# Latent projection: products with rounded weights first, by pairs of channel blocks; one copy later; six dummy pairs

### What is the reference?

```python
x = x + layernorm(attention(layernorm(x)))     # x: 4 x 256 x 512, float32, causal, 32 query heads, 8 groups
x = x + layernorm(ffn(layernorm(x)))           # shared MLP + top 2 of 16 experts

# the part that the change touches, inside attention:
kc = (h @ Wk_down.T)        # h = layernorm(x); the "latents": 256 tokens x 256
vc = (h @ Wv_down.T)        #                                  256 tokens x 256
k  = kc @ Wk_up.T ; v = vc @ Wv_up.T
q  = h @ Wq.T               # only the core's own 128 tokens
```

### What does the change do?

`latents()` takes the channel blocks in pairs. For each pair and each half of the output blocks it first issues the four matmuls of `cut_hi` with `xT_hi`, then the four of `cut_hi` with `xT_lo`, then the four of `cut_lo` with `xT_hi`. The first eight wait only for ScalarE's signal (`hi_done`) on the piece; only the last four wait for VectorE's (`cut_done`). The 48 matmuls are the same ones, in another order. ScalarE now cuts three pieces ahead of the `xT_own` copy, and two behind it. The dummy pairs ahead of the latents are six instead of eleven.

```diff
--- before.py
+++ after.py
@@ -102,7 +102,7 @@
 TO_CUT = [("o", i) for i in range(NG - 3)] + [("o", NG - 2), ("gu", 0), ("gu", 2)]
 KEPT_BACK = [0] + [-1] * (NG - 3) + [0, 1]
 FFN_TO_CUT = [("gu", 3)] + [("dn", u) for u in range(1, PAIRS - 2)] + [("dn", PAIRS - 1)] * 2
-WARM_START, WARM_FIRST, WARM_MIDDLE = 11, 11, 11
+WARM_START, WARM_FIRST, WARM_MIDDLE = 11, 6, 11
 
 
 def build_program(nc, x, mask_in, w_q, w_lat, w_k, w_v, w_o, w_gate, w_gu, w_dn, out):
@@ -359,6 +359,16 @@
                     mm = nc.tensor.matmul(dst, lo_l, hi_r, start=False, stop=stop and n == len(pairs) - 1)
                 return mm
 
+            def high_weights(c, cols):
+
+                pe.wait_ge(hi_done, is_cut(c, cols)[1])
+                return cut_hi[CUT_AT[c] % CUT_SLOTS][:, cols]
+
+            def low_weights(c, cols):
+
+                pe.wait_ge(*is_cut(c, cols))
+                return cut_lo[CUT_AT[c] % CUT_SLOTS][:, cols]
+
             def weights(c, cols):
 
                 pe.wait_ge(*is_cut(c, cols))
@@ -422,13 +432,25 @@
 
             def latents():
 
-                for c, j in [(c, j) for js in ((0, 1), (2, 3)) for c in range(CH) for j in js]:
-                    if c % 2 == 0 and j == 0:
-                        pe.wait_ge(xT_lo_done, 2 + c // 2)
-                    hi, lo = weights(AT["lat", 0], slice(c * QUARTER + j * P, c * QUARTER + (j + 1) * P))
-                    mm = three(bank_lat[j][:, 0:S], hi, lo, xT_hi[:, c, :], xT_lo[:, c, :], c == 0, c == CH - 1)
-                    if c == CH - 1:
-                        mm.then_inc(lat_mm, 1)
+                def cols(c, j):
+                    return slice(c * QUARTER + j * P, c * QUARTER + (j + 1) * P)
+
+                for js in ((0, 1), (2, 3)):
+                    for c0 in range(0, CH, 2):
+                        at = [(c, j) for c in (c0, c0 + 1) for j in js]
+                        pe.wait_ge(xT_hi_done, 2 + c0 // 2)
+                        for c, j in at:
+                            nc.tensor.matmul(bank_lat[j][:, 0:S], high_weights(AT["lat", 0], cols(c, j)), xT_hi[:, c, :],
+                                             start=c == 0, stop=False)
+                        pe.wait_ge(xT_lo_done, 2 + c0 // 2)
+                        for c, j in at:
+                            nc.tensor.matmul(bank_lat[j][:, 0:S], high_weights(AT["lat", 0], cols(c, j)), xT_lo[:, c, :],
+                                             start=False, stop=False)
+                        for c, j in at:
+                            mm = nc.tensor.matmul(bank_lat[j][:, 0:S], low_weights(AT["lat", 0], cols(c, j)), xT_hi[:, c, :],
+                                                  start=False, stop=c == CH - 1)
+                            if c == CH - 1:
+                                mm.then_inc(lat_mm, 1)
 
             def keys(g, bank):
                 terms = [weights(AT["k", 0], slice(c * NG * D + g * D, c * NG * D + (g + 1) * D)) for c in range(UPC)]
@@ -983,10 +1005,10 @@
             xT_high()
             xT_high_half(0)
             xT_high_half(1)
-            cut(2)
+            cut(3)
             act.wait_ge(xT_lo_done, 1)
             copy(xT_own[:], psT[:, 0, :].rearrange("p (c q) -> p c q", c=CH)).then_inc(xT_own_done, 1)
-            cut(3)
+            cut(2)
             for j in range(4):
                 latents_out(j, 0)
             lat_high(0)
```

### Where does the old version spend its time?

One profiled execution on the slowest core, in us unless ns is written; L12 is line 12 of the kernel. 1 busy time (PEld: TensorE's weight loads), 2 busy tenths in 40 slices (PEclk: granted clock), 3 DMA queues, 4 the chain that ended last, 5 costly groups with the idle time before them and its releaser, 6 DMA issues.

```text
span 155.9 us, 2651 instructions; the slowest of 8 cores (154.8 to 155.9 us)
## 1 busy us (share of the span) xinstructions
PE 148.7 (95%) x914; PEld 131.5 (84%) x914; DVE 131.7 (85%) x312; ACT 110.2 (71%) x210; POOL 6.8 (4%) x17
## 2 busy tenths in 40 slices
PE   6989999999999999999999999999999999999970
PEld 6888999899989888888888888888788888888870
DVE  1857368867699999999999998888998899999864
ACT  3156577778599998979798894763865798777600
POOL 1300000000000000000000000011250000000001
PEclk9999999999999999999999999999999999999996
DMA  6799999999997599999872817433486899960002
GB/s 147 166 385 311 332 336 330 338 330 345 341 343 267 166 259 275 311 338 334 328 287 35 306 66 273 135 116 153 137 287 184 308 297 280 296 238 0 2 0 67
DMA packets 6636, 36.83 MB, mean 236 GB/s; under 512 B 864, under 2 KB 1248, under 8 KB 3040
## 3 DMA queue, kind: packets, MB, share of 16 engines
q1 hardware_dynamic: 6480, 36.54, 71.8%
q10 hardware_dynamic: 144, 0.13, 0.2%
HBM read 36.41 MB, written 0.26 MB: 235 GB/s over the span
## 4 chain that ended last, share of the span: by engine, by line
PE 87%; DMA 6%; DVE 3%; SPq 1%; issue 0%; ACT 0%; DVEq 0%
PE psX L395 7%; DMA raw<-w_lat 6%; PE psS L359 5%; PE psS L356 5%; PE psS L355 5%; PE psW L359 5%; PE psW L355 5%; PE psW L356 5%; PE psS L482 4%; PE psQ L359 4%; PE psQ L356 4%; PE psQ L355 4%; PE psS L481 2%; PE psQ L395 2%; PE psO L517 2%; PE psO L513 2%
## 5 line engine op out<-in xcount | busy, mean ns | idle before, releaser
L667 DVE TENSOR_TENSOR cut_lo<-raw,cut_hi 128x1024 fp32r<-128x1024 f32 (+2 forms) x64 | 72.2, 1154 | 4.8 <-ACT cut_hi L902 4.4
L902 ACT ACTIVATE cut_hi<-raw 128x1024 fp32r<-128x1024 f32 (+2 forms) x64 | 61.2, 1000 | 4.9 <-PE psW L359 3.2
L969 ACT ACTIVATE probs<-probs,nmax 128x128 f32<-128x128 f32 (+1 forms) x32 | 14.1, 446 | 0.6 <-DVE nmax L733 0.6
L355 PE MATMUL psS<-cut_hi,xT_hi 128*128 128x512 f32 x36 | 14.3, 398 | 0.0
L356 PE MATMUL psS<-cut_lo,xT_hi 128*128 128x512 f32 x36 | 14.2, 396 | 0.0
L359 PE MATMUL psS<-cut_hi,xT_lo 128*128 128x512 f32 x36 | 14.2, 396 | 0.0
L355 PE MATMUL psW<-cut_hi,o_hi 128*128 128x512 f32 x32 | 13.2, 412 | 0.0
L356 PE MATMUL psW<-cut_lo,o_hi 128*128 128x512 f32 x32 | 12.6, 395 | 0.0
L371 PE MATMUL psX<-ident 128*128 128x128 f32 x66 | 10.3, 327 | 1.5 <-POOL ident L316 1.5
L371 PEld LDWEIGHTS psX<-ident 128*128 128x128 f32 x66 | 9.9, 239 | 1.6 <-POOL ident L316 1.5
L395 PE MATMUL psX<-xT_own,raw 128*128 128x128 f32 x96 | 11.2, 275 | 0.0
(11 more groups left out here) (191 smaller groups left out, 339.1 us busy)
## 6 DMA issues: line engine op xcount, KB each, us to landing
raw<-w_gu SPq DMA_DIRECT2D x10, 1024.0 KB, 7.2
raw<-w_q SPq DMA_DIRECT2D x8, 1024.0 KB, 14.6
raw<-w_o SPq DMA_DIRECT2D x8, 1024.0 KB, 12.1
raw<-w_dn SPq DMA_DIRECT2D x10, 512.0 KB, 5.1
raw<-w_lat SPq DMA_DIRECT2D x2, 512.0 KB, 8.8
raw<-w_k SPq DMA_DIRECT2D x1, 1024.0 KB, 14.1
raw<-w_v SPq DMA_DIRECT2D x1, 1024.0 KB, 17.8
x_own<-x SPq DMA_DIRECT2D x1, 256.0 KB, 3.2
```

Source lines behind the costliest of these rows:

```text
L355: nc.tensor.matmul(dst, hi_l, hi_r, start=start and n == 0, stop=False)
L667: nc.vector.tensor_tensor(cut_piece(cut_lo, piece), raw_piece(piece), fp(cut_piece(cut_hi, piece)), ALU.subtract).then_inc(cut_done, 1)
L902: return nc.scalar.activation(dst, src, ACT.Copy)
L969: nc.scalar.activation(p, p, ACT.Exp, bias=nmax[:, i:i + 1], accum_out=rsum[:, i:i + 1]).then_inc(exp_done, 1)
```

### What were the times without the change?

| what | value |
|---|---|
| time, median of 3 runs (each of them) | 157.7 us (157.4, 157.7, 159.1) |
| span of the profiled execution, slowest core | 155.9 us (all cores 154.8 to 155.9) |
| granted TensorE clock, per core | 0.992 to 1.000 |
| PE busy | 148.7 us, 95% |
| PEld busy | 131.5 us, 84% |
| DVE busy | 131.7 us, 85% |
| ACT busy | 110.2 us, 71% |
| DMA | 36.83 MB, mean 236 GB/s |
| chain that ended last | PE 87%, DMA 6%, DVE 3% |

### What did the forecast say?

TensorE was taken to bound the kernel, with the latent weights' landing setting the time before it. Latents end 0.7 us earlier, less 0.1 us: net 0.6 us of 157.7, so 157.1 us, range 156.3 to 157.9.

### Faster or slower?

Change in run time: -0.42%.

| | before | after |
|---|---|---|
| median of all 20 runs, us | 157.66 | 157.12 |
| median of the runs that are compared, us | 157.66 (20) | 157.00 (16) |
| lowest, us | 157.34 | 156.52 |
| profiled execution, time, us | | 157.18 |
| span of its slowest core, us | 155.9 (core 4) | 155.4 (core 2) |

The ratio is 0.9958, 95% interval 0.9941 to 0.9975: faster by 0.66 us of 157.66 (0.4 to 0.9 us), clear of the noise and under 1%. Executions in which some cores were granted a clock near 0.83 and took some 19 us longer (four of the 20 here) and one of 159.48 us of the last experiment's kernel are left out of every ratio and of the table's second row, but not of the other medians in this text, which is why the medians of the first row differ by only 0.54 us.

What follows compares the result with a forecast made beforehand.

Steps and rivals of the forecast that it cites:

- The main cause: Latents: VectorE subtracts from 12.08 to about 12.75 us, TensorE resumes at 12.92; the change drops VectorE's step from this path.
- The step's size: Latents, channel blocks 2 and 3: rounded products can start at about 12.2 us instead of 12.92, 0.7 us earlier.
- The first pair of blocks must be through in time: Latents: twelve matmuls at 0.12 us start near 10.5 us and end at 12.1 or so, by 12.2.
- The dummy pairs: Ahead of the latents: five fewer (1.2 us) shorten nothing themselves, leaving TensorE idle from about 9.3 to 10.5 us.
- The clock: Idle stretch before the latents halves the granted clock for a few microseconds: about 160 us; slower by over 1%, chance 0.06.
- The moved copy: ScalarE's cutting: last two pieces come about 0.6 us later, still in time as wanted from 13.6 us on.
- What was taken off: After the latents: 0.1 us off for third output block ending closer to fourth and keys' operands ready later relative to TensorE.
- That TensorE hands the gain to the end: After the latents' second wait: TensorE has no listed wait for another engine, so the gain should reach the end.
- What was not in the sum: Second half of the latent weights: landing at about 11.4 us sets the time and is left alone by the change.

Runs made afterwards that it cites:

- the last experiment's kernel: The changed kernel with the old order of the matmuls, three of a weight block together, but with the split waits: 156.98 us, ratio 0.9971.

### Why was the prediction right?

Forecast were 157.1 us and a gain of 0.6 us; measured is a gain of 0.66 us (0.4 to 0.9 us) by the ratio. The median over all 20 executions is 157.12 us, over the 16 that are compared 157.00 us, so that the forecast met the first to 0.02 us by chance.

**The main cause, shown.** The products with rounded weights no longer wait for VectorE's remainder, above all those of channel blocks 2 and 3, whose weights are the third piece to be cut. From the start of ScalarE's rounding of that piece to the first direct query the kernel took 5.81 to 5.83 us on all eight cores before, and takes 5.08 to 5.10 us on six and 4.94 us on two after: 0.73 us less. With the order, the copy and the dummies of the changed kernel but with that wait put back for all of them, the stretch was 5.81 to 5.83 us on seven cores and 5.67 us on one, and the time 157.44 us against 157.42 us before (ratio 0.9996, 0.9978 to 1.0014). Of the 0.74 us that the slowest cores show (5.82 to 5.08), 0.05 us is given back before the first product of the values, which leaves 0.69 us and agrees with the 0.66 us of the time.

**The step's size.** It was said that the rounded products of blocks 2 and 3 start at 12.2 us instead of 12.92, 0.7 us earlier, one VectorE step. Measured: 0.77 us behind the rounding's start instead of 1.51. The Trainium skill's page "Perfetto Trace Analysis", section "DVE / Act Engine Instruction (TENSOR_ADD, Activation, etc)", has an engine's signal reach the others only after the end that the profiler reports. The trace agrees: on the slowest core rounding ends at 12.11 us, VectorE, which waits for the same signal, starts at 12.14, and TensorE's product at 12.25; on all eight cores that product starts 0.14 to 0.15 us behind the end of the rounding.

**The first pair of blocks must be through in time.** Forecast was a start near 10.5 us and an end near 12.1 us, just before 12.2. On the slowest core the twelve products start at 10.72 us and, with four of them every 0.47 us, leave room for the next at 12.24 at the earliest; it started at 12.25. So the pair was in time with nothing to spare. That took the early start of its own rounded products, which don't wait for the remainder either: in the kernel before, its last product started at 12.38 us and the next could have followed at 12.50, where it ran at 12.92. By these rows I estimate that letting only the products of blocks 2 and 3 go ahead would have brought at most 0.4 of the 0.73 us on that core; no run tests this alone.

**The grouping.** The gain also needs the new order: with the split waits but three products of a weight block together, as in the old order, the stretch was 5.37 to 5.52 us on seven cores (ratio 0.9971), as two products pass and the third waits for VectorE.

**The dummy pairs.** It was said that five fewer shorten nothing by themselves and only make room. Six pairs in the kernel before left the stretch at 5.81 to 5.83 us and the time at a ratio of 1.001 (0.9993 to 1.0027). Eleven pairs in the changed kernel held the latents back on every core but the one with the latest landing: the stretch grew to as much as 5.88 us. In the time that can't be told from the changed kernel (0.9966, 0.9954 to 0.9979).

**The clock.** The way to a slower result was that the idle stretch ahead of the latents halves the clock. The stretch was there, 1.35 us on the slowest core, and the granted clock stayed at 1.00 in it (9.37 to 10.72 us) and behind it; with an idle stretch of 1.5 us in the kernel before with six pairs, too.

**The moved copy.** Forecast: the last two pieces come 0.6 us later, which is still in time. They are rounded from 12.49 to 13.63 us, and the products on them run from 13.74 us without an idle gap. With the copy put back the ratio was 0.9951 (0.9938 to 0.9964), so the move brings nothing that can be measured.

**What was taken off.** 0.1 us was for the keys, whose operands become ready later relative to TensorE. Measured: 3.56 us from the first direct query to the first key instead of 3.49, and 11.35 instead of 11.30 us from the first direct query to the first value product. With the old order and the split waits the first is 3.48 us (16.22 to 19.70 on core 4); with the new order and the old waits it is 3.55 us (16.94 to 20.49 on the slowest core). So it is the grouping that costs it. The term had the right sign and was half of what was taken off.

**That TensorE hands the gain to the end.** It was said that TensorE waits for nobody behind the latents, so that the gain reaches the end. From the first value product to the dummies ahead of the feed-forward part it took 73.91 us before and after, on the slowest cores. Not on every core: on core 3 of the changed kernel the direct queries began at 15.75 us, but ScalarE stood 0.98 us for the value weights to land, the first value product waited 0.29 us, and from the first direct query it came 11.88 us later instead of 11.35. That core lost 0.53 us to a late landing, but not because it was early: core 7, whose direct queries began at 15.39 us, found its value weights landed by 24.02 us and took 11.30 us. Whether a larger gain would meet this landing more often is not shown. ScalarE and then TensorE of that core, by their timelines:

```profile
25.17 1.06 ACT L924 ACTIVATE cut_hi<-raw 128x1024 fp32r<-128x1024 f32 x1 [0.98 <-DMA raw<-w_v]
```

```profile
27.63 0.47 PE L348 MATMUL psO<-cut_hi,latv_hi 128*128 128x512 f32 x1 [0.29 <-DVE cut_lo L689]
```

**What was not in the sum.** The landing differs from core to core and from execution to execution by more than the gain: ScalarE starts on the third piece between 9.64 and 11.69 us over the seven profiled executions. The forecast took the 11.41 us of one core for fixed. It came out at 11.48 us on the slowest core, so this cost nothing; that was luck, as one profile could not have promised it.

### What carries over to other kernels?

When a product is a sum of terms whose operands become ready one after another, wait for each operand where it is used, and order the terms so that enough work on the early operand lies between: here the wait alone gave about 0.3 us and the order the other 0.43 us. Look also at the work just ahead of the wait that is removed: here it had to get earlier by the same means, or it would have become the bound. Measure such a change from the event that it hangs on (here the landing) to the next fixed point: that stretch was the same to 0.02 us on all cores before, while the landing itself moved by up to 2 us. When the start of a stage moves forward, look again at filler work ahead of it, which can become the new bound.

### What did the runs show of the hardware?

TensorE's pace differs slightly at the same granted clock. On core 4 of the changed kernel groups of four products of 256 columns start 0.47 us apart, on core 6 mostly 0.45 to 0.46 us (timelines of TensorE, core 4 and then core 6):

```profile
11.89 0.63 PE L447 MATMUL psS<-xT_lo,cut_hi 128*128 128x256 f32 x4
12.36 0.63 PE L450 MATMUL psS<-xT_hi,cut_lo 128*128 128x256 f32 x4
12.83 0.28 PE L443 MATMUL psO<-xT_hi,cut_hi 128*128 128x256 f32 x1
```

```profile
12.09 0.62 PE L447 MATMUL psS<-xT_lo,cut_hi 128*128 128x256 f32 x4
12.54 0.62 PE L450 MATMUL psS<-xT_hi,cut_lo 128*128 128x256 f32 x4
13.00 0.28 PE L443 MATMUL psO<-xT_hi,cut_hi 128*128 128x256 f32 x1
```

That is 0.117 and 0.114 us a product, with the granted clock at 1.00 in both stretches. Over the 36 products behind the wait it makes about 0.14 us, which accounts for the step between 5.09 and 4.94 us from the rounding of the third piece to the first direct query. Its cause is open. The Trainium skill's page "TensorE: Matmul & The Clock Gate", section "Back-to-back issue gap", gives the spacing of isolated matmuls at full clock as the columns over 2.4 GHz and 2.5 ns, 0.109 us for 256 columns; these traces show 0.114 and 0.117 us for products that follow one another at once, each with a weight load of its own, and the measurement decides.
